# GpSimd takes the second and third normalisation, with new orders at both ends

### What does this kernel compute?

```python
x = layernorm(x + L0(x, adj))   # three products with adj*adj and weights W1, W2, W3, relu between
x = layernorm(x + L1(x, adj))   # two graph products, then LSTMs over windows of 1, 2, 3, 4 rows
x = layernorm(x + L2(x, adj))   # graph attention: scores, leaky relu, masked softmax, product
x = layernorm(x + L3(x, adj))   # normalised adjacency, two products, each with a batch norm over all rows

def layernorm(x, eps=1e-5):     # over the last axis, of 128
    m, v = mean(x), var(x)
    return (x - m) / sqrt(v + eps)
```

### What does the change do?

Three things change. GpSimd normalises in norm2 and norm3, by the same formula, in four instructions of 128 x 128, and VectorE no longer does; norm1 stays on VectorE. In body 0 the low parts of weights 3 to 6 are made behind (h2b, 0), those of the other weights and the LSTM biases behind (h2a, 1), where all stood behind (h2b, 1). FIRST and LAST have the same steps in another order; ORDER is as it was. One wait of VectorE, in the step wh, is left out.

```diff
 FIRST = [
     ("ax", 0, 0), ("ax", 1, 0), ("h1", 0, 0), ("h1", 1, 0), ("ah1", 0, 0), ("h2a", 0, 0), ("h2b", 0, 0),
-    ("ah1", 1, 0), ("z", 0, 0), ("h2a", 1, 0), ("h2b", 1, 0), ("oz", 0, 0), ("stats1", 0, 0), ("z", 1, 0),
-    ("norm1", 0, 0), ("oz", 1, 0), ("gax", 0, 0), ("stats1", 1, 0), ("gh", 0, 0), ("norm1", 1, 0), ("ax", 0, 1),
...
+    ("z", 0, 0), ("ah1", 1, 0), ("oz", 0, 0), ("stats1", 0, 0), ("h2a", 1, 0), ("norm1", 0, 0), ("h2b", 1, 0),
+    ("z", 1, 0), ("gax", 0, 0), ("oz", 1, 0), ("stats1", 1, 0), ("gh", 0, 0), ("ax", 0, 1), ("norm1", 1, 0),
...
 LAST = [
...
-    ("backT", 1, 16), ("stats2", 0, 17), ("stats2", 1, 17), ("norm2", 0, 17), ("stat", 1, 16), ("norm2", 1, 17),
+    ("hout", 10, 16), ("norm3", 1, 16), ("agg", 0, 16), ("backT", 0, 16), ("stats2", 0, 17), ("norm2", 0, 17),
+    ("agg", 1, 16), ("backT", 1, 16), ("stat", 0, 16), ("stats2", 1, 17), ("stat", 1, 16), ("norm2", 1, 17),
     ("x2T", 0, 17), ("s1", 0, 17), ("s2", 0, 17), ("lrelu", 0, 17), ("x2T", 1, 17), ("wh", 0, 17),
-    ("rowmax", 0, 17), ("s1", 1, 17), ("s2", 1, 17), ("expo", 0, 17), ("lrelu", 1, 17), ("rowmax", 1, 17),
-    ("wh", 1, 17), ("pT", 0, 17), ("att", 0, 17), ("expo", 1, 17), ("pT", 1, 17), ("stats3", 0, 17), ("att", 1, 17),
-    ("stats3", 1, 17), ("norm3", 0, 17), ("norm3", 1, 17), ("agg", 0, 17), ("agg", 1, 17), ("stat", 0, 17),
-    ("stat", 1, 17),
+    ("rowmax", 0, 17), ("expo", 0, 17), ("s1", 1, 17), ("s2", 1, 17), ("lrelu", 1, 17), ("rowmax", 1, 17),
+    ("pT", 0, 17), ("expo", 1, 17), ("att", 0, 17), ("stats3", 0, 17), ("wh", 1, 17), ("norm3", 0, 17),
+    ("pT", 1, 17), ("att", 1, 17), ("stats3", 1, 17), ("agg", 0, 17), ("agg", 1, 17), ("norm3", 1, 17),
+    ("stat", 0, 17), ("stat", 1, 17),
 ]
...
+            def normalise(n, h, count):
+
+                pool.wait_ge(rstd[n], count)
+                for b in range(BH):
+                    i = pool.tensor_scalar(x2[:, h, b, :], x2[:, h, b, :], lnmv[:, n, h, b, 0:1],
+                                           lnr[:, n, h, b:b + 1], ALU.subtract, ALU.mult)
+                i.then_inc(ready["x2" if n == 1 else "x3"], 1)
...
+                    if step in ("norm2", "norm3"):
+                        normalise(1 + (step == "norm3"), h, half_number(step, t, h) + 1)
...
-                if step == "norm2":
-                    normalise(1, h, x2[:, h], "x2", n + 1)
...
-                if step == "wh":
-                    dve.wait_ge(ready["s1"], n + 1)
...
-                if step == "norm3":
-                    normalise(2, h, x2[:, h], "x3", n + 1)
...
                         chain(V.tensor_copy(wgb, G[0:1, 0, 3 * D:4 * D]))
+                        split_weights(range(3, 3 + SKIPS))
+                    if t == 0 and (step, h) == ("h2a", 1):
+                        split_weights(range(3 + SKIPS, len(SPLITS)))
+                        lstm_biases()
                     if t == 0 and (step, h) == ("h2b", 1):
...
-                        split_weights(range(3, len(SPLITS)))
-                        lstm_biases()
```

More of the change, by code:

```diff
@@ L75 @@
     ("ax", 0, 0), ("ax", 1, 0), ("h1", 0, 0), ("h1", 1, 0), ("ah1", 0, 0), ("h2a", 0, 0), ("h2b", 0, 0),
[3 rows of a table removed]
[L79 to L102, removed]
@@ L103 @@
-    ("tanhc", 9, 2), ("gx", 0, 2), ("inputs", 10, 2), ("gates", 10, 2), ("gah", 1, 2), ("tanhc", 10, 2),
-    ("hout", 10, 2), ("stat", 1, 2), ("gx", 1, 2), ("backT", 0, 2), ("backT", 1, 2),
[3 rows of a table added]
+    ("gates", 0, 1), ("gx", 1, 0), ("tanhc", 0, 1), ("h1", 1, 1), ("hout", 0, 1), ("rest", 0, 1), ("ah1", 0, 1),
+    ("gates", 1, 1), ("hout", 1, 1), ("tanhc", 1, 1), ("h2a", 0, 1), ("gates", 2, 1), ("rest", 1, 1),
+    ("tanhc", 2, 1), ("h2b", 0, 1), ("inputs", 3, 1), ("hout", 2, 1), ("gates", 3, 1), ("tanhc", 3, 1),
@@ new lines @@
+    ("rest", 3, 1), ("hout", 3, 1), ("z", 0, 1), ("gates", 4, 1), ("hout", 4, 1), ("tanhc", 4, 1), ("ah1", 1, 1),
+    ("oz", 0, 1), ("inputs", 5, 1), ("gates", 5, 1), ("h2a", 1, 1), ("tanhc", 5, 1), ("hout", 5, 1),
+    ("stats1", 0, 1), ("inputs", 6, 1), ("h2b", 1, 1), ("gates", 6, 1), ("norm1", 0, 1), ("hout", 6, 1),
+    ("tanhc", 6, 1), ("rest", 6, 1), ("z", 1, 1), ("ax", 0, 2), ("gates", 7, 1), ("oz", 1, 1), ("tanhc", 7, 1),
+    ("gax", 0, 1), ("stats1", 1, 1), ("hout", 7, 1), ("norm1", 1, 1), ("inputs", 8, 1), ("gh", 0, 1),
@@ new lines @@
+    ("gates", 8, 1), ("gax", 1, 1), ("hout", 8, 1), ("gah", 0, 1), ("tanhc", 8, 1), ("inputs", 9, 1), ("gh", 1, 1),
+    ("ax", 1, 2), ("gates", 9, 1), ("gx", 0, 1), ("gah", 1, 1), ("tanhc", 9, 1), ("h1", 0, 2), ("inputs", 10, 1),
+    ("hout", 9, 1), ("gx", 1, 1), ("gates", 10, 1), ("tanhc", 10, 1), ("h1", 1, 2), ("hout", 10, 1), ("ah1", 0, 2),
+    ("backT", 0, 1), ("gates", 0, 2), ("stats2", 0, 2), ("hout", 0, 2), ("tanhc", 0, 2), ("backT", 1, 1),
+    ("h2a", 0, 2), ("norm2", 0, 2), ("gates", 1, 2), ("tanhc", 1, 2), ("hout", 1, 2), ("rest", 0, 2),
@@ new lines @@
+    ("rest", 1, 2), ("s1", 0, 2), ("x2T", 0, 2), ("stats2", 1, 2), ("h2b", 0, 2), ("gates", 2, 2), ("ah1", 1, 2),
+    ("hout", 2, 2), ("s2", 0, 2), ("tanhc", 2, 2), ("inputs", 3, 2), ("lrelu", 0, 2), ("norm2", 1, 2),
+    ("x2T", 1, 2), ("rowmax", 0, 2), ("wh", 0, 2), ("gates", 3, 2), ("hout", 3, 2), ("s1", 1, 2), ("tanhc", 3, 2),
+    ("expo", 0, 2), ("z", 0, 2), ("s2", 1, 2), ("gates", 4, 2), ("tanhc", 4, 2), ("oz", 0, 2), ("hout", 4, 2),
+    ("rest", 3, 2), ("stats1", 0, 2), ("h2a", 1, 2), ("inputs", 5, 2), ("gates", 5, 2), ("lrelu", 1, 2),
@@ new lines @@
+    ("tanhc", 5, 2), ("hout", 5, 2), ("h2b", 1, 2), ("inputs", 6, 2), ("rowmax", 1, 2), ("pT", 0, 2),
+    ("norm1", 0, 2), ("gates", 6, 2), ("att", 0, 2), ("tanhc", 6, 2), ("hout", 6, 2), ("rest", 6, 2),
+    ("stats3", 0, 2), ("z", 1, 2), ("norm3", 0, 2), ("gates", 7, 2), ("tanhc", 7, 2), ("expo", 1, 2), ("wh", 1, 2),
+    ("hout", 7, 2), ("oz", 1, 2), ("inputs", 8, 2), ("gax", 0, 2), ("stats1", 1, 2), ("gates", 8, 2),
+    ("tanhc", 8, 2), ("pT", 1, 2), ("norm1", 1, 2), ("gh", 0, 2), ("hout", 8, 2), ("inputs", 9, 2), ("att", 1, 2),
@@ L105 @@
+    ("agg", 0, 2), ("stats3", 1, 2), ("gax", 1, 2), ("gates", 9, 2), ("gah", 0, 2), ("tanhc", 9, 2), ("gh", 1, 2),
+    ("inputs", 10, 2), ("hout", 9, 2), ("gx", 0, 2), ("agg", 1, 2), ("gates", 10, 2), ("gah", 1, 2),
+    ("hout", 10, 2), ("tanhc", 10, 2), ("stat", 0, 2), ("stat", 1, 2), ("gx", 1, 2), ("backT", 0, 2),
+    ("norm3", 1, 2), ("backT", 1, 2),
 ]
 LAST = [
-    ("gates", 0, 15), ("ax", 0, 15), ("hout", 0, 15), ("tanhc", 0, 15), ("ax", 1, 15), ("rest", 0, 15),
-    ("stats2", 0, 15), ("gates", 1, 15), ("h1", 0, 15), ("hout", 1, 15), ("tanhc", 1, 15), ("h1", 1, 15),
@@ L110 @@
[L110 to L114, removed]
@@ L115 @@
-    ("inputs", 5, 15), ("rowmax", 1, 15), ("gates", 5, 15), ("oz", 0, 15), ("tanhc", 5, 15), ("stats1", 0, 15),
-    ("hout", 5, 15), ("wh", 0, 15), ("inputs", 6, 15), ("norm1", 0, 15), ("h2a", 1, 15), ("gates", 6, 15),
-    ("tanhc", 6, 15), ("h2b", 1, 15), ("hout", 6, 15), ("pT", 0, 15), ("gates", 7, 15), ("att", 0, 15),
[3 rows of a table removed]
-    ("hout", 8, 15), ("gax", 1, 15), ("stats3", 1, 15), ("inputs", 9, 15), ("gah", 0, 15), ("gates", 9, 15),
-    ("norm3", 1, 15), ("gh", 1, 15), ("inputs", 10, 15), ("hout", 9, 15), ("tanhc", 9, 15), ("gx", 0, 15),
@@ L123 @@
[L123 to L136, removed]
-    ("backT", 1, 16), ("stats2", 0, 17), ("stats2", 1, 17), ("norm2", 0, 17), ("stat", 1, 16), ("norm2", 1, 17),
+    ("gates", 0, 15), ("ax", 0, 15), ("tanhc", 0, 15), ("hout", 0, 15), ("ax", 1, 15), ("gates", 1, 15),
@@ new lines @@
+    ("tanhc", 1, 15), ("h1", 0, 15), ("rest", 0, 15), ("rest", 1, 15), ("hout", 1, 15), ("h1", 1, 15),
+    ("stats2", 0, 15), ("gates", 2, 15), ("norm2", 0, 15), ("ah1", 0, 15), ("inputs", 3, 15), ("x2T", 0, 15),
+    ("hout", 2, 15), ("tanhc", 2, 15), ("h2a", 0, 15), ("h2b", 0, 15), ("s1", 0, 15), ("stats2", 1, 15),
+    ("s2", 0, 15), ("gates", 3, 15), ("tanhc", 3, 15), ("rest", 3, 15), ("hout", 3, 15), ("z", 0, 15),
+    ("gates", 4, 15), ("ah1", 1, 15), ("tanhc", 4, 15), ("hout", 4, 15), ("s1", 1, 15), ("oz", 0, 15),
@@ new lines @@
+    ("norm2", 1, 15), ("inputs", 5, 15), ("lrelu", 0, 15), ("x2T", 1, 15), ("rowmax", 0, 15), ("gates", 5, 15),
+    ("expo", 0, 15), ("tanhc", 5, 15), ("h2a", 1, 15), ("h2b", 1, 15), ("hout", 5, 15), ("stats1", 0, 15),
+    ("s2", 1, 15), ("lrelu", 1, 15), ("inputs", 6, 15), ("rowmax", 1, 15), ("gates", 6, 15), ("hout", 6, 15),
+    ("tanhc", 6, 15), ("rest", 6, 15), ("norm1", 0, 15), ("z", 1, 15), ("gates", 7, 15), ("tanhc", 7, 15),
+    ("hout", 7, 15), ("wh", 0, 15), ("oz", 1, 15), ("pT", 0, 15), ("inputs", 8, 15), ("stats1", 1, 15),
@@ new lines @@
+    ("gates", 8, 15), ("norm1", 1, 15), ("gax", 0, 15), ("att", 0, 15), ("tanhc", 8, 15), ("hout", 8, 15),
+    ("inputs", 9, 15), ("stats3", 0, 15), ("expo", 1, 15), ("wh", 1, 15), ("gh", 0, 15), ("pT", 1, 15),
+    ("gates", 9, 15), ("att", 1, 15), ("tanhc", 9, 15), ("norm3", 0, 15), ("hout", 9, 15), ("gah", 0, 15),
```

(17 more changed lines are left out.)

### Where does the old version spend its time?

One profiled execution on the slowest core, in us unless ns is written; L12 is line 12 of the kernel. 1 busy time (PEld: TensorE's weight loads), 2 busy tenths in 40 slices (PEclk: granted clock), 3 DMA queues, 4 the chain that ended last, 5 costly groups with the idle time before them and its releaser, 6 DMA issues.

```text
span 1423.6 us, 25658 instructions
## 1 busy us (share of the span) xinstructions
PE 1364.3 (96%) x8804; PEld 1209.4 (85%) x8804; DVE 1199.2 (84%) x3639; ACT 941.7 (66%) x1981; POOL 289.9 (20%) x475
## 2 busy tenths in 40 slices
PE   8899999999999999999999999999999998868987
PEld 6799998989898989899998989898989998754465
DVE  3757989889889888888989888988888889885777
ACT  4456676665767576676666676757666666746778
POOL 0111212112121212121111212121212112110067
PEclk9999999999999999999999999999999999988999
DMA  3000000101010100001010100000000000054524
GB/s 113 16 8 9 16 31 9 38 1 43 4 31 16 31 16 23 23 9 38 9 38 1 46 1 31 16 31 16 30 17 15 32 1 16 16 196 171 160 88 153
DMA packets 29885, 55.40 MB, mean 39 GB/s; under 512 B 3394, under 2 KB 4676, under 8 KB 29636
## 3 DMA queue, kind: packets, MB, share of 16 engines
q1 hardware_dynamic: 29764, 53.84, 11.0%
HBM read 28.66 MB, written 25.17 MB: 38 GB/s over the span
## 4 chain that ended last, share of the span: by engine, by line
PE 84%; DVE 10%; ACT 3%; issue 1%; POOL 0%; SPq 0%; DMA 0%; DVEq 0%; POOLq 0%; ACTq 0%
PE G L814 30%; PE F L708 12%; PE F L719 7%; PE F L892 4%; PE F L805 3%; PE F L696 2%; PE F L798 2%; PE F L677 2%; PE F L737 2%; PE F L731 2%; PE F L687 2%; PE F L743 2%; PE F L792 2%; PE F L775 2%; PE F L751 1%; PE F L725 1%
## 5 line engine op out<-in xcount | busy, mean ns | idle before, releaser
L971 ACT ACTIVATE G<-G,gbias 128x512 f32<-128x512 f32 (+2 forms) x448 | 240.0, 539 | 118.6 <-PE G L814 118.0
L814 PE MATMUL G<-XW,wih 128*128 128x256 f32 (+2 forms) x1584 | 293.1, 323 | 5.7 <-DVE XW L1283 3.4
L814 PEld LDWEIGHTS G<-XW,wih 128*128 128x128 f32 x1584 | 240.0, 190 | 25.4 <-DVE XW L1283 4.9
L814 PE MATMUL G<-hs,whh 128*128 128x256 f32 (+2 forms) x1152 | 207.0, 315 | 0.3 <-DVE hs L1288 0.2
L588 POOL TENSOR_TENSOR XW<-H,XW 128x256 fp32r<-128x256 f32 (+1 forms) x112 | 103.4, 943 | 470.3 <-ACT XW L979 468.6
L708 PE MATMUL F<-y2T,w 128*128 128x512 f32 x768 | 191.2, 398 | 7.0 <-DVE y2T L1158 7.0
L814 PEld LDWEIGHTS G<-hs,whh 128*128 128x128 f32 x1152 | 171.6, 189 | 8.2 <-DVE hs L1293 0.5
L708 PEld LDWEIGHTS F<-y2T,w 128*128 128x128 f32 x768 | 140.1, 188 | 40.0 <-issue 10.1
L984 ACT ACTIVATE tanhc<-cell 128x512 f32<-128x512 f32 (+2 forms) x176 | 89.9, 511 | 52.2 <-DVE cell L1257 28.5
L719 PE MATMUL F<-w,h2T 128*128 128x128 f32 x1024 | 119.5, 275 | 0.0
L719 PEld LDWEIGHTS F<-w,h2T 128*128 128x128 f32 x1024 | 118.1, 192 | 1.2
(11 more groups left out here) (194 smaller groups left out, 2851.8 us busy)
## 6 DMA issues: line engine op xcount, KB each, us to landing
xin<-in_x SPq DMA_DIRECT2D x32, 256.0 KB, 2.6
x_dram<-x SPq DMA_DIRECT2D x32, 256.0 KB, 2.0
hpre_dram<-E SPq DMA_DIRECT2D x32, 256.0 KB, 2.0
X<-hpre_dram SPq DMA_DIRECT2D x8, 1024.0 KB, 9.3
X<-x_dram SPq DMA_DIRECT2D x8, 1024.0 KB, 5.4
out_rows<-fin SPq DMA_DIRECT2D x32, 256.0 KB, 2.0
AGG<-in_l_wihT SPq DMA_DIRECT2D x1, 1024.0 KB, 7.3
AGG<-in_l_whhT SPq DMA_DIRECT2D x1, 768.0 KB, 7.7
```

The costliest lines, as they stand in the source:

```text
L814: i = mm(o, weights[:, a, g * D:(g + 1) * D], data[d], start=first and (a, d) == PASSES[0], stop=last and (a, d) == PASSES[-1], skip_group ...
L971: act.activation(gact[:, 0:width] if g == GATE_G else G[:, g, 0:width], G[:, g, 0:width], ACT.Tanh, bias=gbias[:, p - 1, g:g + 1], scale=1 ...
```

### How fast was the old version?

| | before |
|---|---|
| device time, median of 3 (range) | 1426.29 us (1425.1 to 1426.31) |
| profiled execution: own time, span of the trace | 1425.38 us, 1423.6 us |
| PE busy | 1364.3 us (96%) |
| PE weight loads busy | 1209.4 us (85%) |
| DVE busy | 1199.2 us (84%) |
| ACT (ScalarE) busy | 941.7 us (66%) |
| POOL busy | 289.9 us (20%) |
| chain that ended last | PE 84%, DVE 10%, ACT 3% |

### Faster or slower?

The edit cost 1.9% of the run time.

The changed kernel took 1453.12 us (median of 6 runs, 1452.55 to 1454.01) against 1426.3 us: ratio 1.0189, 95% interval 1.0178 to 1.0201. It is slower by 27 us, where 12 us faster was forecast. Its profiled execution has a span of 1450.8 us, 27.2 us over that of before.

The account below looks back on a forecast made before the run. The prediction took TensorE to bound the middle and VectorE the end from 1180 us. From 1426.3 us it took 1 (middle), 5.5 (head) and 5.5 (tail), giving 1414.3 us; 8 times in 10 between 1406 and 1423.

Parts of the forecast that it names:

- The head: From 40 to 60 us: the 3.9 us wait for z's low part goes, about 1.5 us of clock returns: 5.5 us.
- The middle: From 200 to 1000 us: TensorE sets the time, GpSimd has room; at most 5 us to win, counted as 1.
- The pace of GpSimd: One normalising instruction on GpSimd estimated at 0.35 to 0.6 us, up to 1 us more per half than on VectorE.
- The strongest way to the other side: GpSimd's list order, normalising before low parts and roots: TensorE waits 1.5 us in 14 middle bodies, 1435 us; slower 0.09.
- The relief of VectorE: Last three bodies: twelve halves, 1.37 us each, take about 11 to 16 us off VectorE; half counted, 7 us.
- The end: From 1180 us VectorE bounds: 7 us from its relief, less 1.5 for GpSimd on the last chain: 5.5 us gained.

### Why was the prediction wrong?

The kernel became 27 us slower because GpSimd hands over the half that norm2 makes 1.43 us after TensorE wants it, once in every middle body, and because its slower normalisation lies on the chain of the last three bodies. The first is 17.2 us of waiting, and with what goes along with it 21.0 us over bodies 3 to 14. The second, with the new list of the last three bodies, is 10.7 us. The head, all up to body 3, gave 4.8 us back.

- **The middle: wrong, and it decided the result.** The step was that TensorE sets the time there, that GpSimd has room (156 busy of 800 us), and that so only a gain of 1 us was possible. A busy share says nothing of a hand-over. Half 0 was ready 1.60 us ahead of its reader before. GpSimd takes 3.4 us for a half where VectorE took 1.11, and starts it 0.87 us later, behind the other half's root. Undoing the order alone (half 0 ahead of that root, same work and engines) took the wait of 1.43 us away, the body period from 78.67 to 77.08 us (before: 76.92) and the kernel from 1453.1 to 1434.3 us. With norm2 back on VectorE and norm3 left on GpSimd the period was 76.94 us.
- **The pace of GpSimd: mis-sized.** I estimated 0.35 to 0.6 us an instruction from a plain copy and a tiny addition. It measured 0.84 in the mean (median 0.80), so a half costs 2.3 us more, not up to 1. A copy of 512 columns at 611 ns is no measure for four instructions of 128 columns with two arithmetic steps and two scalars for each partition. The "GPSIMD Engine Reference" of the Trainium skill, section "Engine selection", says that GpSimd is about twice as slow for elementwise work with two inputs and nearly at line rate with one. Here the streamed input is one, and four instructions took 3.4 us against 1.11, so it was three times as slow; the measurement decides. The relief of VectorE was sized too high the same way: I took 1.37 us for a half, four records of 342 ns end to end, but the records overlap and four take 1.11.
- **The strongest way to the other side came near, by another mechanism.** At a chance of 0.09 it had GpSimd's list order cost some 1.5 us in each middle body, 1435 us in all. It had the order the other way round, though: the normalisation was to hold up the roots and the low parts, while what the trace shows is the other half's root in front of the normalisation. Measured were 1.75 us a body. It counted 14 middle bodies where there are 12, and its condition was misplaced (an instruction over 1 us; 0.84 was enough), as it was never set against the 1.60 us that the trace of before shows between VectorE's end and the transpose. It also left the end out.
- **The head: right in size, partly by luck.** Set-up spread out and the wait for z's low part gone were to give 5.5 us; the head gained 4.8, that wait fell from 3.9 to 0.6 us and the granted clock from 40 to 60 us is 1.00 where it was 0.83. But the sum had nothing there for GpSimd, and in body 2, the first with norm2 and norm3, it takes some back: with the old lists and set-up the move alone made the head 4.3 us longer. Set-up and new order together gave 9.1 us against that kernel.
- **The end: wrong in sign.** I expected 7 us from VectorE's relief less 1.5 for GpSimd. It cost 10.7. VectorE was busy there, but the chain ran through the normalisation itself: x2T and agg waited 6.9 us for it before and 13.7 us after, when it was on GpSimd. From one kernel to the next with nothing else changed, VectorE in bodies 15 to 17 saved 8.1 us (176.8 to 168.7), and the old list of these bodies, with GpSimd still normalising, 3.1 us (179.9 to 176.8).

What stays open: how much of the head's gain is the set-up and how much the new FIRST, which were not taken apart (the spread set-up with the old lists and everything on VectorE was not run); and why 24 products of TensorE in body 0, the same in every kernel, take 3.0 us in some executions and 5.0 in others. These 2 us are two fifths of the head's gain; before and after both had the short time, so their difference is free of it.

### What carries over to other kernels?

Before work is moved to an engine with room, read from the timeline how long each product lay ready before it was read: a slower engine may use up that time and no more, and what exceeds it is paid once for each repetition. An engine that works in list order should do what the bound engine waits for first, ahead of side work for a later half; here that order was worth 19 us with the same work. Where stages have chains of a few dependent steps, as at the end, keep the faster engine: the best kernel here normalises on GpSimd only up to body 14, and took 1420.3 against 1427.1 us. Even there the move itself gained nothing where TensorE sets the time: bodies 3 to 14 took 1.8 us more than before, and the head, with its spread set-up and new order, 4.6 us less.

### What did the runs show of the hardware?

- A subtraction and multiplication of 128 x 128 fp32 with two scalars for each partition takes 789 to 1302 ns on GpSimd (median 797), and 342 ns on VectorE, where four in a row overlap and take 1.11 us together.
- VectorE and GpSimd do hold each other up, before the change as after it, and means hide it. The leaky relu of VectorE, 128 x 512 with both inputs in SBUF, has a mean of 983 ns before and 986 after. But 12 of its 32 instructions take 1.47 to 1.51 us, in both kernels, and each of these runs beside GpSimd's subtraction for the low parts of the LSTM inputs; the other 20 take 0.68 to 0.69 us. Two of them from one middle body of before:

```profile
611.69 2.57 POOL L588 TENSOR_TENSOR XW<-H,XW 128x336 fp32r<-128x336 f32 x2 [9.82 <-ACT XW L979]
611.89 1.48 DVE L1225 SCALAR_TENSOR_TENSOR E<-E 128x512 f32<-128x512 f32 x1
...
620.75 0.68 DVE L1225 SCALAR_TENSOR_TENSOR E<-E 128x512 f32<-128x512 f32 x1
```

  The "GPSIMD Engine Reference" of the Trainium skill, section "Key points", says that GpSimd shares its SBUF interfaces with VectorE, with contention for VectorE's instructions of two SBUF inputs. The trace agrees. The change added a little of it: the product for s1, also with two SBUF inputs, went from 291 to 305 ns in the mean; its longest instructions take 0.90 us before and 0.82 after. Of GpSimd's 256 normalising instructions 64 took over 820 ns, and 63 of these ran beside an instruction of VectorE with two SBUF inputs.
- Lists suit the engines that they are laid out for: with all on VectorE the new lists needed 23 us more of span outside the middle bodies than the old ones (8.4 of it at the three entries that were moved, 2.0 at the slow products of body 0).
